# Superposition weights of the last eight units summed on TensorE instead of VectorE

### What is the reference?

```python
phase = jnp.arctan2(Ii * Rj - Ri * Ij, Ri * Rj + Ii * Ij)
f = jnp.cos(phase) * strength[..., None]      # strength: batch x 4 x 4
sup_r = jnp.einsum('bijd,bjd->bd', f, R)
sup_i = jnp.einsum('bijd,bjd->bd', f, I)
norm = jnp.sqrt(jnp.sum(sup_r ** 2 + sup_i ** 2, axis=-1, keepdims=True) + 1e-08)
```

### What was edited?

For units 8 to 15 the weights are no longer built by ScalarE and VectorE. ScalarE makes, once per tile, sixteen 128x128 diagonal matrices in F32, each with one strength (or one sum of strengths) per batch row. For each of the four weights TensorE multiplies one diagonal with a tile of ones and three diagonals with the clamped `apart` of the pairs, all F32, and sums the four products in PSUM. VectorE multiplies `z` by the weights straight from PSUM. The transposes of a finished tile now follow the weighing of the next even unit.

```diff
+        def weight_banks(v):
+            return banks[:, v % 2 * 2:v % 2 * 2 + 2].rearrange("p a f -> p (a f)").rearrange("p (j f) -> p j f", f=HD)
...
             def open_weights(v):
                 act.wait_ge(pair_summed, v + 1)
+                if v >= HALF_U:
+                    nc.scalar.activation(apart[:], apart[:], ACT.Relu, bias=four, scale=-1.0).then_inc(opened, 1)
+                    return
...
+            def diagonals(t):
+                if t == BT:
+                    act.wait_ge(z_part, part_of(PAIRS - 1, PLANES - 1, 1))
+                elif t >= BT + 2:
+                    act.wait_ge(weighed, 2 * (t - BT - 1))
+                for i in range(MODS):
+                    for j in range(MODS):
+                        at = i * MODS + j
+                        by = s_sum[:, t, j:j + 1] if i == j else scaled_s[:, t, at:at + 1]
+                        ins = nc.scalar.mul(diagonal[t % 2][:, at], ident, by)
+                ins.then_inc(diagonal_done, 1)
...
+                if i in (4 * HALF_U + 7, 4 * HALF_U + 15, 4 * HALF_U + 23):
+                    diagonals(v // 2 + 1)
...
             squares(HALF_U + 1)
+            diagonals(BT)
             inverse(HALF_U + 1)
...
             def close_weights(v):
+                if v >= HALF_U:
+                    return
...
             def add_up(v):
-                then(nc.vector.tensor_tensor(u[:], z[:, v % SLOTS],
-                                             weight[:].unsqueeze(2).to_broadcast([P, MODS, ENC, HD]), ALU.mult))
+                if v >= HALF_U:
+                    dve.wait_ge(weighed, v - HALF_U + 1)
+                    dve.wait_ge(paired, min(v + 2, SUPS))
+                    by = weight_banks(v)
+                else:
+                    by = weight[:]
+                then(nc.vector.tensor_tensor(u[:], z[:, v % SLOTS], by.unsqueeze(2).to_broadcast([P, MODS, ENC, HD]),
+                                             ALU.mult))
...
             pairs(HALF_U)
+            dve.wait_ge(z_part, part_of(PAIRS - 1, PLANES - 1, 1))
+            nc.vector.memset(ones[:], 1.0).then_inc(ones_set, 1)
...
-            for t in range(BT - 1, TILES):
-                sup_turn(t)
+            def weigh(v):
+                t = v // 2
+                pe.wait_ge(opened, v + 1)
+                if v % 2 == 0:
+                    pe.wait_ge(diagonal_done, t - BT + 1)
...
+                for j in range(MODS):
+                    out = weight_banks(v)[:, j]
+                    nc.tensor.matmul(out, diagonal[t % 2][:, j * MODS + j], ones[:], start=True, stop=False)
+                    others = [i for i in range(MODS) if i != j]
+                    for i in others:
+                        last = nc.tensor.matmul(out, diagonal[t % 2][:, i * MODS + j], apart[:, couple(i, j)],
+                                                start=False, stop=i == others[-1])
+                last.then_inc(weighed, 1)
+
+            for v in range(HALF_U, SUPS):
+                weigh(v)
+                if v % 2 == 0:
+                    sup_turn(v // 2 - 1)
+            sup_turn(TILES - 1)
```

More of the change, by code:

```diff
@@ L549, in attend_and_project @@
         weight = over(82, "pos_weight", [P, MODS, HD], F32)
+        diagonal = [over(kb, f"pos_diagonal_{i}", [P, MODS * MODS, P], F32) for i, kb in enumerate((134, 142))]
+        ones = over(150, "pos_ones", [P, HD], F32)
         banks = ctx.enter_context(nc.psum_tensor("att_banks", [P, RING, N512], F32))
@@ L645, in attend_and_project @@
         opened = sem("pos_opened")
+        diagonal_done = sem("pos_diagonal_done")
+        ones_set = sem("pos_ones_set")
+        weighed = sem("pos_weighed")
         unit_done = sem("pos_unit_done")
@@ L1747, in _ @@
                         sup_turn(2)
-            for t in range(BT - 1, TILES):
-                sup_turn(t)
+            def weigh(v):
[3 more added lines that the diff above has]
+                    pe.wait_ge(diagonal_done, t - BT + 1)
+                if v == HALF_U:
+                    pe.wait_ge(ones_set, 1)
+                    pe.wait_ge(imag_out, 2 * PAIRS)
+                elif v >= HALF_U + 2:
+                    pe.wait_ge(unit_done, v - 1)
+                for j in range(MODS):
[11 more added lines that the diff above has]
+            sup_turn(TILES - 1)
 def measurement(nc, sup_scr, raw, late_cols, amp_high, amp_low, top_weights, top_raw):
```

### What did one profiled run look like?

How to read it: one execution, slowest core, us unless ns; L and a number is a source line. 1 busy time by engine, 2 the same in 40 slices (tenths; PEclk the granted TensorE clock), 3 DMA queues, 4 the chain that set the end, 5 groups by cost and what they waited for, 6 DMA issues and landing times. The chain is left out here.

```text
span 3068.0 us, 34157 instructions
## 1 busy us (share of the span) xinstructions
PE 2755.0 (90%) x13272; PEld 2311.8 (75%) x13272; DVE 1741.7 (57%) x1717; ACT 1271.7 (41%) x2204; POOL 505.4 (16%) x259
## 2 busy tenths in 40 slices
PE   8999999999799999999969999999799878940488
PEld 6878888788688788887858887888688666830386
DVE  3352233522334422344226898999967799879625
ACT  2132221322212322123222777877764577545421
POOL 4000000000000000000011676777632100000000
PEclk9999999999899999999989999999899988975699
DMA  5324433244433343333444655555457546632300
GB/s 181 96 90 137 151 124 96 90 137 151 158 97 96 131 143 131 97 96 129 142 144 121 182 164 166 146 154 158 162 216 274 178 165 216 237 115 90 130 11 22
DMA packets 263481, 423.92 MB, mean 138 GB/s; under 512 B 12233, under 2 KB 195321, under 8 KB 252306
## 3 DMA queue, kind: packets, MB, share of 16 engines
q1 hardware_dynamic: 220258, 339.17, 34.6%
q10 hardware_dynamic: 41872, 82.32, 7.5%
q0 software_dynamic: 1184, 0.18, 0.1%
HBM read 320.96 MB, written 104.86 MB: 139 GB/s over the span
## 5 line engine op out<-in xcount | busy, mean ns | idle before, releaser
L271 DVE TENSOR_TENSOR enc_w_low<-enc_raw,enc_w_high 128x1024 fp32r<-128x1024 f32 x272 | 332.9, 1224 | 954.3 <-ACT enc_w_high L179 954.3
L179 ACT CAST enc_w_high<-enc_raw 128x1024 fp32r<-128x1024 f32 x272 | 286.1, 1052 | 1120.9 <-PE enc_banks L24 1120.8
L22 PE MATMUL enc_banks<-enc_w_high,enc_x_high 128*128 128x512 f32 x1024 | 400.5, 391 | 28.0 <-DVE enc_w_low L271 28.0
L22 PE MATMUL enc_banks<-enc_h_high,enc_w_high 128*128 128x512 f32 x1024 | 400.4, 391 | 8.8 <-DVE enc_h_low L343 8.8
L23 PE MATMUL enc_banks<-enc_w_low,enc_x_high 128*128 128x512 f32 x1024 | 400.2, 391 | 0.0
L24 PE MATMUL enc_banks<-enc_h_high,enc_w_low 128*128 128x512 f32 x1024 | 400.2, 391 | 0.0
L24 PE MATMUL enc_banks<-enc_w_high,enc_x_low 128*128 128x512 f32 x1024 | 400.1, 391 | 0.0
L23 PE MATMUL enc_banks<-enc_h_low,enc_w_high 128*128 128x512 f32 x1024 | 399.8, 390 | 0.0
L900 ACT ACTIVATE att_pv<-att_v,att_wts 128x128 f32<-128x128 f32 x976 | 292.8, 399 | 0.7 <-POOL att_wv_low L1221 0.7
L1221 POOL TENSOR_TENSOR att_wv_low<-att_w_raw,att_wv_high 128x256 fp32r<-128x256 f32 x16 | 18.4, 1159 | 1542.9 <-ACT att_wv_high L849 1542.8
L22 PEld LDWEIGHTS enc_banks<-enc_w_high,enc_x_high 128*128 128x128 f32 x1024 | 193.3, 189 | 68.3 <-DVE enc_w_low L271 28.5
(11 more groups left out here) (241 smaller groups left out, 5197.0 us busy)
## 6 DMA issues: line engine op xcount, KB each, us to landing
enc_raw<-w_enc SPq DMA_DIRECT2D x256, 512.0 KB, 3.5
rows<-s_scratch SPq DMA_DIRECT2D x64, 1024.0 KB, 6.0
s_scratch<-enc_h_rows ACTq DMA_DIRECT2D x32, 1024.0 KB, 4.9
o_scratch<-att_pv ACTq DMA_DIRECT2D x64, 256.0 KB, 3.6
rows<-o_scratch SPq DMA_DIRECT2D x16, 1024.0 KB, 5.8
pos_z<-z_scratch SPq DMA_DIRECT2D x16, 1024.0 KB, 6.5
enc_raw<-x_st SPq DMA_DIRECT2D x16, 512.0 KB, 4.5
enc_raw<-w_top1x SPq DMA_DIRECT2D x16, 512.0 KB, 3.5
```

The costliest lines, as they stand in the source:

```text
L22: pe.matmul(out, w_high, x_high, start=first, stop=False)
L179: nc.scalar.copy(w_high[:, ring], raw[:, slot(n)]).then_inc(high_done, 1)
L271: nc.vector.tensor_tensor(w_low[:, ring], raw[:, slot(n)], w_high[:, ring].bitcast(F32), ALU.subtract).then_inc(low_done, 1)
```

### How long did it take before?

| what | value |
|---|---|
| median of 3 runs | 3068.68 us (3068.4 to 3069.36) |
| profiled execution, its own time | 3070.21 us |
| its span | 3068.0 us |
| mean granted TensorE clock | 0.949 |
| TensorE busy | 2755.0 us (90%) |
| VectorE busy | 1741.7 us (57%) |
| ScalarE busy | 1271.7 us (41%) |

### What was predicted before the run?

VectorE, busy 49.35 of 50 us, was taken to set the pace; seven shorter rounds gain 14 us, the last unit loses 3, the fill 0.3: net about 10.7 us, giving 3058 us, range 3051 to 3071.

### Did it help?

The edit hardly moved the run time (-0.35%).

| | before | after |
|---|---|---|
| median | 3068.57 us (3064.61 to 3070.6, 8 runs) | 3056.75 us (3055.3 to 3061.53, 8 runs) |
| span of the profiled execution | 3068.0 us | 3053.7 us |
| mean granted TensorE clock | 0.949 | 0.965 |

The ratio of the times is 0.9965, 95% interval 0.9954 to 0.9976: the kernel is faster by 7.4 to 14.1 us (0.0024 and 0.0046 of 3068.57), 11.8 us by the medians.

What follows compares the result with a forecast made beforehand.

Steps and rivals of the forecast that it cites:

- VectorE sets the pace, and its multiply-adds are what counts: Units 8 to 15: VectorE, 19.3 us per unit, bounds the round; without 3.38 us of multiply-adds it needs 15.9 us.
- Reading the weights from PSUM costs VectorE nothing: VectorE's multiplication by the weights: its 512-wide operations take 0.69 us from PSUM and from SBUF alike.
- An F32 matmul of 256 columns costs 0.45 us at the high clock and 0.9 us at the low one: TensorE's added matmuls: about 0.45 us each at the high clock, 0.9 us at the low clock.
- Sixteen matmuls take 8.7 us, since the clock has fallen before each unit: Between Relu and multiplication: the clock rises about 3 us after TensorE resumes, so a unit's sixteen take about 8.7 us.
- Rounds of 17.1 us for 19.1: Seven rounds of units 8 to 15: about 17.1 us each for 19.1, gaining 14 us.
- The diagonals delay every second Relu by 1.4 us and so lengthen its round: ScalarE's sixteen diagonals per tile, 0.30 us each, precede the next Relu and delay it about 1.4 us every second unit.
- a chain of 16.4 us: One round: multiplication to Relu's start 5.97 us, Relu 1.57, matmuls 8.7, handovers 0.2; slightly above VectorE's 15.9 us.
- The last unit loses 3 us: Last unit, with nothing to overlap: 8.7 us of matmuls replace 2.08 + 3.38 us, losing 3 us.
- The fill of ones costs 0.3 us: Filling the tile of ones for TensorE's matmuls adds 0.3 us.
- The strongest rival: Clock stays low through the matmuls: sixteen take 14 us, round 21.9 us, kernel near 3097 us; slower given 0.13.

### Why was the prediction right?

The forecast was 3058 us (3051 to 3071), faster; the kernel took 3056.75 us, 11.8 us less than before. The main cause is that VectorE, which was busy all the time while units 8 to 15 were superposed, lost 27 us of multiply-adds there, and that the sixteen F32 matmuls per unit on TensorE that replace them, slow since the clock has fallen before each unit, give 18 us of it back. In what follows a round is the time from one unit's multiplication by the weights to the next one's, the distances are the squared lengths that VectorE hands to ScalarE's Relu, and the stretch is the time from unit 8's first step to the measurement stage. The steps of the forecast, one by one:

- **VectorE sets the pace, and its multiply-adds are what counts: right, and the main cause of the outcome.** With the eight multiply-adds put back on VectorE beside TensorE's weighing, the kernel took 3071.9 us and its rounds were again 19.92 and 18.72 us; with two of the three terms simply left out of the kernel before, it took 3041.5 us. The work taken off VectorE is worth 27 us; the change keeps 9.2 us of it in the stretch (166.08 to 156.91 us), 11.8 us by the medians.
- **Reading the weights from PSUM costs VectorE nothing: right.** The multiplication takes 2.29 us from PSUM as it did from SBUF. The Trainium skill, PSUM — Partial Sum Buffer, section "Specifications (TRN2)", says that VectorE and ScalarE can access PSUM in parallel at full bandwidth as long as banks do not collide. For VectorE's reads this trace agrees, with its 2.29 us.
- **An F32 matmul of 256 columns costs 0.45 us at the high clock and 0.9 us at the low one: right.** With the clock kept up, sixteen took 7.0 us, 0.44 us each; at the start of unit 8, with the clock low, the first four took 3.57 us (2733.05 to 2736.62), 0.89 us each. The F32R matmuls of 256 columns in the measurement stage follow each other in 0.12 us at the high clock. The Trainium skill, FP8 and Floating Point Precision, section "TensorE Precision Notes", says that true FP32 takes four passes through the array. The trace comes near it: 0.44 against 0.12 us, 3.7 times as long.
- **Sixteen matmuls take 8.7 us, since the clock has fallen before each unit: right in kind, up to 0.8 us too low.** From the first record to the multiplication it took 8.9 to 9.7 us, of which some 0.2 us are the handover. That the low clock is the reason was shown by idle matmuls placed between the weighings: where they filled TensorE's time, sixteen took 7.0 us.
- **Rounds of 17.1 us for 19.1: right.** From distances to distances the seven rounds took 133.54 us before (2734.17 to 2867.71) and 120.51 after (2729.62 to 2850.13), 19.1 and 17.2 us each: 13.0 us gained where 14 were forecast. That the sum met 17.1 is partly luck, as the diagonals show.
- **The diagonals delay every second Relu by 1.4 us and so lengthen its round: the delay is there, its price was wrong.** The forecast put 0.7 us per round for it on top of a chain of 16.4 us. The Relus were 0.65 to 1.0 us late. But with the diagonals made earlier and no Relu late, the eight multiplications spanned 119.99 us, exactly as with them late. The forecast came out because matmuls longer than assumed made up for a delay that cost nothing by itself: the clock rose every 17.07 us in both kernels, in the middle of each unit's matmuls, and the rounds kept to that (last section).
- **The last unit loses 3 us: 3.7.** From its Relu to its multiplication it took 7.1 us before and 10.8 after.
- **The fill of ones costs 0.3 us: 0.2.** From unit 8's first step to its distances it took 14.50 us before and 14.70 after.

Summed as the prediction did it, the stretch gains 13.03 - 3.66 - 0.20 = 9.17 us for a forecast of 10.7. The interval of the measured gain, 7.4 to 14.1 us, holds both. That the median gain of 11.8 us lies nearer to the forecast than the stretch's 9.2 is luck too, as nothing here shows the 2.6 us between them to come from the change. What the two profiled executions differ by ahead of the stretch (4.75 us) is put down to variation from execution to execution, as kernels with the same work up to there reach it at times that differ by up to 5.5 us (2717.3 to 2722.8 us).

The strongest rival, a clock that stays low through the matmuls, did not come about: the mean granted clock was 0.77 from 2750 to 2800 us and 0.80 from 2800 to 2850, each unit's matmuls starting low and ending high.

Where the rest of the 27 us went: with the diagonals made earlier and idle matmuls keeping the clock up, the kernel took 3047.8 us and the stretch was 9.9 us shorter than with the change alone. The other 8.0 us (146.99 - 138.95) are the weighings with nothing to hide them: 5.1 us in the last unit, 2.5 in the first, which starts at the low clock, 0.5 in unit 14. The two parts of the 9.9 us do not add up singly: idle matmuls alone, too few for every second unit, brought 1.5 us, all of it in the last unit, and earlier diagonals alone nothing. More idle matmuls without moving the diagonals were not tried, so how much of the 9.9 us the clock alone could bring stays open.

### What carries over to other kernels?

Moving work off the engine that sets the pace gains no more than the chain that replaces it allows: add up the new chain (here distances, Relu, sixteen matmuls, multiplication, 17.1 us) and compare it with what is left on that engine (15.9 us), and charge the last round, where nothing overlaps, in full. Cost matmuls in a stretch where TensorE was idle at the clock it will have there: here sixteen cost 9 us, not the 7 of the high clock. Giving TensorE something to do between helped only where it filled the pauses before every unit.

### What did the runs show of the hardware that was not expected?

Relieving a chain of a wait need not shorten it when the clock is part of it. In the changed kernel unit 10's weighing ran 4.10 us at granted clock 0.50 and 5.12 us at 1.00 until the multiplication; with the diagonals moved and the Relu no longer late, 4.86 and 4.74 us. Of the 0.76 us that it began sooner before the rise of the clock it lost half again, as a matmul takes 0.89 us before the rise and 0.44 after it.

The rises themselves stayed where they were. The clock rose from 0.50 to 1.00 once in each unit's weighing, 17.07 us apart, whether the Relus were late (2755.13, 2772.20, 2789.26 us and so on) or not (2759.48, 2776.55, 2793.62). With the diagonals moved the multiplication followed the rise by 4.35 us in unit 8 and by 4.87 us in the last two units, where the rounds had settled at 17.07 us; in the changed kernel it followed by 4.66 to 5.48 us, with rounds of 16.83 to 17.43 us. With idle matmuls alone the clock rose in every second unit, 34.13 us apart, and from unit 11 on two rounds together took 34.3 us. So the rounds kept to the rises of the clock, and only where it no longer fell between the units did they come down to VectorE's 15.9 us. This is read from the traces; no run was made to test it. Nor is the distance the same in every kernel: with the multiply-adds back on VectorE, whose own rounds were 19.3 us, the rises came 17.1 to 20.5 us apart.

In the kernels with idle matmuls and in the changed one, TensorE's first two records of a weighing took 0.70 us, the time at the high clock, after idle times of 0.7 to 1.6 us, 0.88 to 1.22 us after 4.56 us, and 1.22 us after 6.77 us and more.
